# Dense phases of a four-layer graph network written out by chunks, with two buffers for rows and sums

## What was changed

`dense_phase` no longer uses loops in the program: each engine's list has all seven chunks written out. DVE's order becomes: first half of chunk 0, first half of chunk 1, then for each chunk i its second half followed by the first half of chunk i+2. The rows `y` and the sums `s` have two buffers each, chosen by `i % 2`; `yt` and `o` stay single. New are a semaphore `used`, which DVE raises when the second half of a chunk is done and which PE awaits before the products of the next one, and a wait of ACT's "turn" for the product of the chunk before. In `gat_out` DVE's wait for the landed stores moves to the head of the first half of the chunk two later, which takes the same `s` buffer; a small scratch (`den`) moves to `k.tmp`.

```diff
@@ class Chunk
-        self.y, self.yt, self.s, self.o = (f[:, m * w:(m + 1) * w].rearrange("p (b c) -> p b c", c=C)
-                                           for m in range(4))
+        parts = [f[:, m * w:(m + 1) * w].rearrange("p (b c) -> p b c", c=C) for m in range(6)]
+        self.ys, self.ss, self.yt, self.o = parts[0:2], parts[2:4], parts[4], parts[5]
+        self.used = k.sem(name + "_used")
+
+    def select(self, i):
+
+        self.y, self.s = self.ys[i % 2], self.ss[i % 2]
@@ dense_phase
         def _(dve):
-            with dve.Fori(0, NCH) as i:
-                link.loop(i, before.links + after.links)
+            def first_half(i):
+                c.select(i)
+                if stores and i >= 2:
+                    dve.wait_ge(c.room, i)
                 before(c, dve, i)
-                if mats:
-                    dve.wait_ge(c.product, i + 1)
+            first_half(0)
+            for i in range(NCH):
+                if i + 1 < NCH:
+                    first_half(i + 1)
+                c.select(i)
+                dve.wait_ge(c.product, i + 1)
                 after(c, dve, i)
-            link.end(NCH)
+                if stores:
+                    dve.wait_ge(c.to_store, i + 1)
+                dve.sem_inc(c.used, 1)
...
         def _(act):
-            with act.Fori(0, NCH) as i:
+            for i in range(NCH):
+                c.select(i)
                 for n, job in enumerate(jobs):
                     if job == "turn":
                         act.wait_ge(c.turned, i + 1)
+                        if i:
+                            act.wait_ge(c.product, i)
...
+                pe.wait_ge(c.copied, i + 1)
+                if i:
+                    pe.wait_ge(c.used, i)
+                for m, mat in enumerate(mats):
...
-                with sp.Fori(0, NCH) as i:
+                for i in range(NCH):
+                    c.select(i)
                     sp.wait_ge(c.to_store, i + 1)
@@ stage_gat_out
-        den = c.o[:, 0, 0:BC * H1].rearrange("p (b h) -> p b h", h=H1)
+        den = k.tmp[:, 0:BC * H1].rearrange("p (b h) -> p b h", h=H1)
...
-        dve.wait_ge(c.room, i + 2)
```

More of the change, by code:

```diff
@@ L1766, in _ @@
                         job(c, act).then_inc(c.given, 1)
[L1768 to L1772, removed]
+        @block.tensor
+        def _(pe):
+            for i in range(NCH):
+                c.select(i)
+                pe.wait_ge(c.rows_ready, i + 1)
+                for bank, lo, up in halves():
+                    for b in range(lo, up):
+                        last = pe.transpose(k.psum[bank][:, (b - lo) * C:(b - lo + 1) * C], c.y[:, b, :],
+                                            k.ident[:, :])
+                last.then_inc(c.turned, 1)
+                pe.wait_ge(c.copied, i + 1)
+                if i:
+                    pe.wait_ge(c.used, i)
+                for m, mat in enumerate(mats):
                     for bank, lo, up in halves():
                         for b in range(lo, up):
[L1775 to L1784, removed]
+                            last = pe.matmul(k.psum[2 + 2 * m + bank][:, (b - lo) * C:(b - lo + 1) * C],
+                                             c.yt[:, b, :], mat[:, :], start=True, stop=True)
+                last.then_inc(c.product, 1)
         if stores:
```

## What the kernel has to compute

```python
def reference(x, src, dst, edge_attr_3, edge_weight1, ...):
    edge_index = jnp.stack([src, dst])
    x = _layernorm(x + _L0_gnn_ref(x, t_emb, edge_index, g1, bn1, W1, b1, ...), axis=-1)   # two GCN convolutions
    x = _layernorm(x + _L1_gnn_ref(x, edge_index, W, att_src, att_dst, bias), axis=-1)      # graph attention, 4 heads
    x = _layernorm(x + _L2_gnn_ref(x, edge_attr_3, edge_weight1, Wq, Wk, Wv, ...), axis=-1) # attention, 8 heads
    x = _layernorm(x + _L3_gnn_ref(x, edge_index, W_msg, b_msg, W_upd, b_upd), axis=-1)     # message passing
    return x
```

## The kernel as it stood

| | before |
|---|---|
| median of 3 runs | 14159.45 us (14145.98 to 14161.3) |
| the profiled execution, its own time | 14126.28 us |
| its span in the profile | 14124.5 us |
| PE busy | 10366.1 us, 73% |
| DVE busy | 8581.6 us, 61% |
| ACT busy | 3731.1 us, 26% |
| POOL busy | 6913.6 us, 49% |

### Its profile

The page is one execution under the profiler, slowest core; times in us unless marked ns, Lnnn a source line. Parts: engine busy times, 40 slices in busy tenths (PEclk is TensorE's granted clock), DMA queues, the critical chain, the costliest instruction groups (busy, mean ns, idle before and its releaser), DMA issues. The chain is left out here.

```text
span 14124.5 us, 254722 instructions
## 1 busy us (share of the span) xinstructions
PE 10366.1 (73%) x45199; PEld 6920.0 (49%) x45200; DVE 8581.6 (61%) x36079; ACT 3731.1 (26%) x12262; POOL 6913.6 (49%) x7336
## 2 busy tenths in 40 slices
PE   5999994566663797847777779899477777566497
PEld 4777773466662344412222246676344444355344
DVE  7555554588889101157777767777455555699601
ACT  0222220122220000048888842222111111122100
POOL 0777777777776000047777730000277777566100
PEclk9555555555555898879999999999555555599698
DMA  0000000566665666645555552322255555544184
GB/s 28 2 2 2 2 2 19 143 192 193 192 192 151 222 252 225 221 91 107 107 107 107 107 77 71 72 71 70 77 156 156 156 156 156 115 131 130 32 301 154
DMA packets 1812382, 1676.68 MB, mean 119 GB/s; under 512 B 271444, under 2 KB 1664048, under 8 KB 1773712
## 3 DMA queue, kind: packets, MB, share of 16 engines
q1 hardware_dynamic: 1291008, 1199.97, 27.9%
q0 software_dynamic: 234960, 339.86, 11.7%
q10 hardware_dynamic: 286272, 135.29, 3.3%
HBM read 1160.30 MB, written 514.00 MB: 119 GB/s over the span
## 5 line engine op out<-in xcount | busy, mean ns | idle before, releaser
L1395 POOL DMA_INDIRECT acc<-tab_kv,idx x1664 | 1591.8, 957 | 2363.8 <-POOLq L2115 1839.4
L1395 POOL DMA_INDIRECT room<-tab_h,idx x1664 | 1589.9, 955 | 2163.0 <-POOLq L2115 1630.4
L1474 PE MATMUL banks<-acc,room 128*128 128x512 f32 x3328 | 1649.2, 620 | 542.7 <-ACT acc L1424 408.9
L852 POOL DMA_INDIRECT by_dst<-x,h x1568 | 1656.0, 1056 | 487.2 <-issue 477.7
L1424 ACT ACTIVATE acc<-ident,room 128x128 f32<-128x128 f32 x5824 | 1748.2, 387 | 463.4 <-DMA room<-tab_h,idx 438.5
L1495 DVE TENSOR_SCALAR room<-ramp,loc 128x128 f32<-128x128 f32 x6656 | 1823.3, 319 | 12.1 <-PEq L2115 0.7
L852 POOL DMA_INDIRECT by_src<-big,h x1568 | 1535.4, 979 | 499.2 <-issue 477.1
L1476 PE MATMUL banks<-room 128*128 128x132 f32 (+1 forms) x6656 | 1160.9, 304 | 448.2 <-DVE room L1495 204.7
L1474 PEld LDWEIGHTS banks<-acc,room 128*128 128x128 f32 x3328 | 573.2, 191 | 1618.0 <-issue 1342.6
L1519 DVE TENSOR_REDUCE room<-banks 128x4 f32<-128x1024 f32 x832 | 1018.8, 1225 | 477.9 <-PE banks L1474 461.7
L1146 DVE SCALAR_TENSOR_TENSOR acc<-acc,h,banks 128x128 f32<-128x128 f32 x3966 | 1084.1, 343 | 297.7 <-DMA cells<-acc 293.6
(11 more groups left out here) (411 smaller groups left out, 16027.1 us busy)
## 6 DMA issues: line engine op xcount, KB each, us to landing
big<-cells SPq DMA_DIRECT2D x262, 1568.0 KB
cells<-acc SPq DMA_DIRECT2D x1985, 64.0 KB, 1.5
cells<-acc ACTq DMA_DIRECT2D x1984, 64.0 KB
head_rows<-room SPq DMA_DIRECT2D x416, 264.0 KB, 3.5
room<-head_rows SPq DMA_DIRECT2D x416, 264.0 KB, 2.9
acc<-w_rows SPq DMA_DIRECT2D x208, 512.0 KB, 4.2
value_rows<-acc SPq DMA_DIRECT2D x416, 256.0 KB, 2.9
room<-value_rows SPq DMA_DIRECT2D x416, 256.0 KB, 2.9
```

The lines of the kernel that those rows point to most:

```text
L852: pool.indirect_dma_start(self.target, bass.IndirectOffsetOnAxis(self.slots[:, t:t + 1], axis=0), self.rec[:, t, :], None).then_inc(self.s ...
L1395: pool.indirect_dma_start(far[:, m % BODY, 0:row], None, table, bass.IndirectOffsetOnAxis(k.idx[:, m:m + 1], axis=0)).then_inc(k.gathered[ ...
L1474: last = pe.matmul(k.psum[G * (j % MAX_RING) + t][:, :], oh, rhs, start=True, stop=True)
```

## On the chip

New time over old: 0.9794, so faster.

The changed kernel takes 13863.98 us (median of 8 runs, 13860.14 to 13882.48) against 14159.76 us (8 runs, 14144.61 to 14166.69): a ratio of 0.9794 over all runs, 95% interval 0.9783 to 0.9804 (the quotient of the two medians is 0.9791), 296 us less. The forecast was 13857 us in a range of 13815 to 13900.

The account below looks back on a forecast made before the run. PE and DVE take turns in eight dense phases, with 387.5 us of DVE waits. Gains 275.8 - 1.8 + 20.6 + 7.5 = 302.1 us, taken from the 14159.45 us median, give 13857 us, range 13815 to 13900.

Parts of the forecast that it names:

- The cycle: Eight dense phases: overlapping PE with DVE leaves 111.7 of 387.5 us of waits for products, gaining 275.8 us.
- ACT's order: Square root queues behind ACT's turn; 0.65 us slack in `gcn_in`, late only in the second first half, 1.8 us in all.
- The loops: Seven dense phases without stores: 42 turn-overs of 0.49 us give 20.6 us; register steps costed at nothing.
- The stores: `gat_out`: wait for landed stores is not removed but falls in five chunks instead of six, gaining 7.5 us.
- PE's clock: `msg_sum` at the high level, 4.05 us a chunk; `msg_mid` products at the trace's 5.15 us.
- The rest of the program: Outside the eight dense phases: the other 92.6% of the span runs the same instructions and stays unchanged.
- The rival with the clock up everywhere: Message phases: PE's clock rises, `msg_mid` and `msg_out` return 19 us more, 13838 us; chance 12%.
- Slower DVE beside busy PE: Dense phases: DVE's 540 us busy would be 54 us longer at 10%, 13911 us; chance 7%.
- No overlap: Dense phases: ACT's late turn stalls each first half, only loops and stores won, 28 us, 14131 us; chance 4%.
- Stalls of straight code: Written-out chunks: instruction fetch stalls in each of 56 chunks, 549 us at two a chunk, 14406 us; chance 2%.

Follow-up runs that it names:

- run with a slow turn: Changed kernel with six extra 512-element activations on ACT ahead of each turn of `gcn_in` alone; `gcn_in` 77.4 us against 61.9.
- run without overlap: Kernel before with its eight dense phases written out by chunks, old DVE order, single buffers; ratio to before 0.9975, 35 us less.
- run with free buffers: Changed kernel with two own buffers for each of the two stored products of `gat_out`; ratio to before 0.9768.
- early release: Changed kernel with product banks freed after DVE's last read in four phases, and ACT turning the next chunk ahead of roots; ratio to before 0.9741.

## Review

### Why the prediction was right

**The cycle.** Right phase by phase: five of eight lengths within 0.5 us, `msg_mid` 1.6 longer, `gcn_out` and `gat_out` 3 shorter. The waits for products came to 114.5 us against 111.7.

**ACT's order.** Right. The root was asked 0.74 us after ACT had finished the turn (forecast: 0.65 of slack), and only the second first half was late, by 0.4 us in `gcn_in` and by 0.85 in `gcn_mid` and `gcn_out`, where its wait for SiLU was 1.9 us and not 1.0: 2.1 us in all against 1.8. The run with a slow turn shows what was avoided.

**The loops.** Under-sized. What the dense phases gave beyond waits and stores is 306.8 - 273.0 - 7.4 = 26.4 us, where the forecast had 20.6 - 1.8 = 18.8. The short register steps, costed at nothing, gave some of their upper bound of 11 us. The run without overlap agrees: its 30 us, less the 4.7 us by which its wait for stores fell and with the 3.6 us by which its waits for products grew, are 29.

**The stores.** Right: 7.4 us against 7.5, and the run with free buffers shows the rest of the wait to be bare.

**PE's clock.** `msg_sum` ran at the upper level as taken (granted clock 0.89), except that its first products took 3.36 us; later ones 1.83. That its waits came to 17.7 us against 17.5 is luck: a later chunk took 3.66 us and not 4.05, since the transposes took 0.93 and began right behind the products, and the slow first chunk made up for it. In `msg_mid` it was between the levels (granted clock 0.73) after 3.94 us of idle time, and the wait was 37.3 us against 35.0. The rival with the clock up everywhere did not come true here; in the early release it did for `msg_mid`, at 1.7 us of idle time.

**The rest of the program.** This step missed. I took the other 92.6% as unchanged. They grew by 28 us in the first pair of profiles, of which 22 are the value pass, reproduced in every kernel with the written-out phases and nothing added behind them, and caused by the place of DVE's loop. The error was hidden in the total: the dense phases gave 5 us more than forecast, and passes that vary by some tens of us from run to run cover the rest. By medians the gain was 296 us against 302. With the 22 us known, the same sum would have given 13879 us, so that the median came within 7 us of the forecast is in part luck.

**The rivals.** Slower DVE beside busy PE: no, 1.08 to 1.09 us for 896 elements with PE at work. No overlap: no. Stalls of straight code: none in the dense phases, where most linked operations follow each other at 0.03 to 0.04 us and the rest at up to 0.15, and where one longer gap, 0.23 us in `gat_out`, has no releaser. The Trainium skill, "Runtime: NRT & Kernel Launch", section "Instruction fetch mechanics", names the taken branch as what breaks sequential fetch. The trace agrees in part: of what was paid here half was paid at a taken branch (0.29 us and not 0.19), but half at a step inside the loop, and in a loop that the change had not touched. That it is fetch, no run here shows.

### What to carry to other kernels

Where the busy times of two engines nearly add up to a phase, they take turns, and the price of overlap can be worked out chunk by chunk from the timeline: what stays is PE's chain less the work that stands beside it, so short first halves and long second halves gain least. Release a buffer at the last read of it, not at the end of the work that began with the read, and check the order of the engine between the two, whose list may hold the next turn behind a late request. When code is added or removed ahead of a tight loop, compare the length of that loop as well: here it moved by 22 us, as much as buffers of their own for the stores gave.

### What the runs showed that I had not expected

A loop of 104 turns that no edit touched took 0.2 us more in each turn when DVE's list ahead of it had 701 instructions more, and the changed kernel gave them back with 67 further ones; 424 and 123 on PE and ACT did nothing. The 0.2 us are two steps of DVE's sequencer, 0.1 at the branch and 0.1 at a fixed place of the list that had come to lie inside the loop. And PE's clock decided half of what the early release gave in `msg_mid`: with 3.94 us of idle time before the products both matrices took 5.0 to 5.9 us, with 1.7 us 3.4.
